# A transformer block's last stage: mask spread from its turned copy, DVE work in another order, gathers issued ahead

### Which function is being tuned?

```python
# after layer 0 (attention and a mixture of experts with a shared expert):
x = x + tanh(g_xattn[1]) * L1_xattn(layernorm(x), ctx, patch_lens, W_in, b_in, g_res, g_init)
x = x + tanh(g_ffn[1]) * L1_ffn(layernorm(x), router_w, router_b, expert_w, expert_b)

def L1_ffn(h, router_w, router_b, expert_w, expert_b):
    logits = einsum('bsh,eh->bse', h, router_w) + router_b
    _, top = top_k(softmax(logits), 2)                       # 2 of 8 experts
    mask = one_hot(top, 8).sum(axis=-2)                      # 0 or 1 for each token and expert
    return einsum('bse,ehd,bsd->bsh', mask, expert_w, h) + einsum('bse,eh->bsh', mask, expert_b)
```

### What was edited?

On GpSimd the gathers run further ahead: 4 are issued at the start, then 2 in each of the first eight steps, then 3 in every 4 steps, at the end of a step; the add waits once for the gathers of four tiles. On PE the mask of a tile is transposed first in its step, and the spread uses the transposed, copied mask: 8 matmuls that contract 32 rows each, with a 0/1 selector (own_row), on two row groups in turn; W_in's product (mix) comes right ahead of the expert products. ACT copies the turned mask first in its step. On DVE the additions and statistics come first, then the choice of experts with the mask, then the weighting.

```diff
--- before.py
+++ after.py
@@ -119,7 +119,7 @@
     LAGS = 6
     REGION = NT * P + P
     SPARE = NS - NT
-    AHEAD = 3
+    AHEAD = 4
 
     with ExitStack() as ctx:
         def sb(name, shape, dt=F32):
@@ -134,10 +134,10 @@
         CV = sb("CV", [P, NT * D])
         VALL = sb("VALL", [P, NT * D])
 
-        CW = [P, P, P, P, E, E, NS, 1, SEQ, TURN * E]
+        CW = [P, P, P, P, E, E, NS, 1, SEQ, TURN * E, 1]
         CO = [sum(CW[:i]) for i in range(len(CW))]
         cst = sb("cst", [P, sum(CW)])
-        identf, upper, ones, decay, exp_no, exp_no8, tile_start, patch_no, place_no, regions = (
+        identf, upper, ones, decay, exp_no, exp_no8, tile_start, patch_no, place_no, regions, row_no = (
             cst[:, o:o + w] for o, w in zip(CO, CW))
         ident16 = sb("ident16", [P, P], F16)
         halfneg = sb("halfneg", [P, 1])
@@ -272,6 +272,7 @@
         picked = sb("picked", [P, 2, 2, E], F16)
         mask1 = sb("mask1", [P, 2, 3 * 32], F16)
         mask1T = sb("mask1T", [3 * 32, 2, P], BF16)
+        own_row = sb("own_row", [P, E], BF16)
         z = vp.rearrange("p s b h c -> p s (b h c)").rearrange("p s (e t) -> p s e t", e=E)
 
         ROWS = E * REGION + SPARE * P
@@ -597,7 +598,7 @@
             def gather(t):
                 pool.indirect_dma_start(out=XN2[:, t, 0:D], out_offset=None, in_=sorted_y,
                                         in_offset=bass.IndirectOffsetOnAxis(ap=places[:, t:t + 1], axis=0))\
-                    .then_inc(y_in[t % 4], 16)
+                    .then_inc(y_in[t // 4 % 4], 16)
 
             pool.wait_ge(places_known, 1)
             for done in stored:
@@ -605,14 +606,16 @@
             for t in range(AHEAD):
                 gather(t)
 
+            def gathered(x):
+
+                return min(AHEAD + 2 * x, AHEAD + 2 * NC + max(x - NC, 0) * 3 // 4, NT)
+
             def last_step(stage):
                 x, v, f, a = (stage(i) for i in (0, 2, 4, 6))
                 if x:
-                    if x.t + AHEAD < NT:
-                        gather(x.t + AHEAD)
                     if x.slot == 0:
                         pool.wait_ge(S["h_added"], Tile(x.quad).done())
-                    pool.wait_ge(y_in[x.slot], 16 * (x.quad + 1))
+                        pool.wait_ge(y_in[x.quad % 4], 64 * (x.quad // 4 + 1))
                     pool.tensor_tensor(X[:, x.cols(D)], X[:, x.cols(D)], XN2[:, x.t, 0:D], ALU.add)\
                         .then_inc(S["l_x2"], 1)
                 if v or a:
@@ -643,6 +646,9 @@
                         pool.wait_ge(S["c_put"], Tile(f.quad).done())
                     pool.tensor_tensor(X[:, f.cols(D)], X[:, f.cols(D)], DP[:, f.cols(D)], ALU.add)\
                         .then_inc(S["l_added"], 1)
+                if x:
+                    for t in range(gathered(x.t), gathered(x.t + 1)):
+                        gather(t)
 
             walk_flat(NT, 12, last_step)
 
@@ -812,6 +818,10 @@
 
             def last_step(stage):
                 l, f, n, b, m = (stage(i) for i in (3, 4, 7, 8, 10))
+                if m:
+                    act.wait_ge(S["l_summed"], m.freed())
+                    act.wait_ge(S["l_mask_turned"], m.done())
+                    nc.scalar.copy(mask1T[:, m.par, :], bank16(0)[0:3 * 32, 512:512 + P]).then_inc(S["l_mask_kept"], 1)
                 if l:
 
                     act.wait_ge(S["l_hnT_done"], l.freed())
@@ -832,10 +842,6 @@
                         act.wait_ge(S["l_masked"], b.freed(back=4))
                     act.wait_ge(S["l_xnT_done"], b.done())
                     nc.scalar.copy(xnT4[:, b.slot, :], PS[:, 2, 0:P]).then_inc(S["l_xnT_kept"], 1)
-                if m:
-                    act.wait_ge(S["l_summed"], m.freed())
-                    act.wait_ge(S["l_mask_turned"], m.done())
-                    nc.scalar.copy(mask1T[:, m.par, :], bank16(0)[0:3 * 32, 512:512 + P]).then_inc(S["l_mask_kept"], 1)
 
             walk(act, NT, 12, last_step, early=filling)
 
@@ -1094,6 +1100,7 @@
 
             def split_router_bias():
 
+                dve.tensor_scalar(own_row[:], exp_no, row_no, None, ALU.is_equal)
                 dve.memset(rbs[:], 0.0).then_inc(bias_ready, 1)
                 dve.tensor_scalar(rb1[:], rb1[:], 1.0 / 32, None, ALU.mult).then_inc(bias_ready, 1)
                 dve.wait_ge(bias_ready, 2)
@@ -1216,35 +1223,48 @@
 
             def last_step(stage):
                 w, a, r, m, o = (stage(i) for i in (1, 6, 9, 10, 12))
-                if w:
-                    dve.wait_ge(S["l_x2"], w.done())
-                    dve.bn_stats(st[:, w.par, :], X[:, w.cols(D)]).then_inc(S["l_stats"], 1)
                 if a:
                     dve.wait_ge(S["l_added"], a.done())
                     dve.wait_ge(S["l_mixed"], a.done())
                     dve.tensor_tensor(X[:, a.cols(D)], PS[:, 1, 0:D], X[:, a.cols(D)], ALU.add).then_inc(S["l_x3"], 1)
                 if w:
-                    dve.wait_ge(S["l_shifts"], w.freed())
-                    dve.wait_ge(S["l_stats"], w.done())
-                    dve.nop(nofuse=True)
-                    dve.bn_aggr(mm[:, w.par, 0, :], st[:, w.par, :]).then_inc(S["l_moments"], 1)
+                    dve.wait_ge(S["l_x2"], w.done())
+                    dve.bn_stats(st[:, w.par, :], X[:, w.cols(D)]).then_inc(S["l_stats"], 1)
                 if a:
                     dve.wait_ge(S["l_x3"], a.done())
                     dve.nop(nofuse=True)
                     dve.bn_stats(str_[:, a.par, :], X[:, a.cols(D)]).then_inc(S["l_stats2"], 1)
                 if r:
+                    both = [P, 2, E]
+                    copies = [P, 3 * 32 // E, E]
                     dve.wait_ge(S["l_routed"], r.done())
                     dve.nop(nofuse=True)
                     dve.max(mx8[:, r.par, :], PS[:, 3, 0:E]).then_inc(S["l_choice"], 1)
+                if w:
+                    dve.wait_ge(S["l_shifts"], w.freed())
+                    dve.wait_ge(S["l_stats"], w.done())
+                    dve.nop(nofuse=True)
+                    dve.bn_aggr(mm[:, w.par, 0, :], st[:, w.par, :]).then_inc(S["l_moments"], 1)
+                if r:
+                    dve.wait_ge(S["l_choice"], r.done(4, 0))
+                    dve.nop(nofuse=True)
+                    dve.max_index(ix8[:, r.par, :], mx8[:, r.par, :], PS[:, 3, 0:E]).then_inc(S["l_choice"], 1)
                 if a:
                     dve.wait_ge(S["l_shifts"], a.freed() + 4)
                     dve.wait_ge(S["l_stats2"], a.done())
                     dve.nop(nofuse=True)
                     dve.bn_aggr(mm[:, a.par, 1, :], str_[:, a.par, :]).then_inc(S["l_moments2"], 1)
                 if r:
-                    dve.wait_ge(S["l_choice"], r.done(4, 0))
-                    dve.nop(nofuse=True)
-                    dve.max_index(ix8[:, r.par, :], mx8[:, r.par, :], PS[:, 3, 0:E]).then_inc(S["l_choice"], 1)
+                    dve.wait_ge(S["l_choice"], r.done(4, 1))
+                    dve.tensor_tensor(picked[:, r.par], exp_no.unsqueeze(1).to_broadcast(both),
+                                      ix8[:, r.par, 0:2].unsqueeze(2).to_broadcast(both), ALU.is_equal)\
+                        .then_inc(S["l_choice"], 1)
+                if r:
+                    dve.wait_ge(S["l_mask_turned"], r.freed())
+                    dve.wait_ge(S["l_choice"], r.done(4, 2))
+                    dve.tensor_tensor(mask1[:, r.par, :].rearrange("p (c e) -> p c e", e=E),
+                                      picked[:, r.par, 0:1, :].to_broadcast(copies),
+                                      picked[:, r.par, 1:2, :].to_broadcast(copies), ALU.add).then_inc(S["l_choice"], 1)
                 if m:
 
                     dve.wait_ge(S["l_spread"], m.done())
@@ -1252,24 +1272,10 @@
                     dve.tensor_tensor(z[:, m.par], PS[:, 4:6, :].rearrange("p b (e t) -> p (b e) t", t=P),
                                       xnT4[:, m.slot, :].unsqueeze(1).to_broadcast([P, E, P]), ALU.mult)\
                         .then_inc(S["l_masked"], 1)
-                if r:
-                    both = [P, 2, E]
-                    dve.wait_ge(S["l_choice"], r.done(4, 1))
-                    dve.tensor_tensor(picked[:, r.par], exp_no.unsqueeze(1).to_broadcast(both),
-                                      ix8[:, r.par, 0:2].unsqueeze(2).to_broadcast(both), ALU.is_equal)\
-                        .then_inc(S["l_choice"], 1)
                 if o:
                     dve.wait_ge(S["l_summed"], o.done())
                     dve.tensor_tensor(X[:, o.cols(D)], PS[:, 6 + o.par, 0:D], X[:, o.cols(D)], ALU.add)\
                         .then_inc(S["l_out_ready"], 1)
-                if r:
-                    dve.wait_ge(S["l_mask_turned"], r.freed())
-                    dve.wait_ge(S["l_spread"], r.freed())
-                    dve.wait_ge(S["l_choice"], r.done(4, 2))
-                    copies = [P, 3 * 32 // E, E]
-                    dve.tensor_tensor(mask1[:, r.par, :].rearrange("p (c e) -> p c e", e=E),
```

(47 more changed lines are left out.)

### Where does the old version spend its time?

The page is one execution under the profiler, slowest core; times in us unless marked ns, Lnnn a source line. Parts: engine busy times, 40 slices in busy tenths (PEclk is TensorE's granted clock), DMA queues, the critical chain, the costliest instruction groups (busy, mean ns, idle before and its releaser), DMA issues. The chain is left out here.

```text
span 517.0 us, 20997 instructions
## 1 busy us (share of the span) xinstructions
PE 459.3 (89%) x6894; PEld 360.3 (70%) x6895; DVE 376.2 (73%) x1197; ACT 285.0 (55%) x803; POOL 297.9 (58%) x742
## 2 busy tenths in 40 slices
PE   1789999989998999989597899998998699999998
PEld 0457777766666766756256787886655599888998
DVE  3568999987688988863366855554666588888985
ACT  2358999977787878863422444444424344434431
POOL 4545665575666776755571222226852898888530
PEclk9999999998799999995989999999999699999999
DMA  7920100000000000000023576763100011111001
GB/s 247 405 97 4 35 16 5 5 15 12 6 11 11 11 6 16 8 20 13 22 78 132 166 205 205 212 207 97 36 16 6 17 33 36 41 36 36 27 22 32
DMA packets 27020, 33.61 MB, mean 65 GB/s; under 512 B 5593, under 2 KB 21777, under 8 KB 26449
## 3 DMA queue, kind: packets, MB, share of 16 engines
q0 software_dynamic: 6272, 17.57, 11.2%
q1 hardware_dynamic: 20112, 15.02, 9.0%
q10 hardware_dynamic: 576, 0.26, 0.2%
HBM read 24.82 MB, written 7.86 MB: 63 GB/s over the span
## 5 line engine op out<-in xcount | busy, mean ns | idle before, releaser
L921 DVE TENSOR_REDUCE negm<-PS 128x4 f16<-128x512 f32 x128 | 82.1, 683 | 5.3 <-PE PS L1299 5.0
L671 ACT ACTIVATE pexp<-PS 128x512 f32<-128x512 f32 x128 | 69.3, 593 | 17.8 <-PE PS L1315 16.1
L1630 PE MATMUL PS<-w,vp 128*128 128x128 f32 x512 | 63.3, 277 | 0.0
L1630 PEld LDWEIGHTS PS<-w,vp 128*128 128x128 f32 x512 | 60.5, 194 | 0.0
L578 POOL DMA_DIRECT2D wst<-in_rt_gate_up_dram x40 | 21.5, 539 | 59.3 <-PE PS L1522 58.2
L1328 PE MATMUL PS<-pexp,vp 128*32 128x64 f32 x2048 | 52.3, 234 | 2.1 <-ACT pexp L671 1.5
L1522 PE MATMUL PS<-xsT,wst 128*128 128x128 f32 x320 | 46.0, 287 | 8.6 <-ACT xsT L778 4.6
L1522 PEld LDWEIGHTS PS<-xsT,wst 128*128 128x128 f32 x320 | 38.7, 191 | 15.8 <-ACT xsT L778 11.2
L1328 PEld LDWEIGHTS PS<-pexp,vp 128*32 128x32 f32 x2048 | 35.8, 116 | 17.0 <-issue 8.9
L549 POOL DMA_INDIRECT sorted_x<-VALL,posu x32 | 32.9, 1027 | 14.1 <-issue 7.4
L774 ACT ACTIVATE oS<-PS 128x256 f32<-128x256 f32 x40 | 15.3, 383 | 45.3 <-PE PS L1522 45.3
(11 more groups left out here) (239 smaller groups left out, 1254.1 us busy)
## 6 DMA issues: line engine op xcount, KB each, us to landing
wst<-in_rt_gate_up_dram POOLq DMA_DIRECT2D x40, 256.0 KB, 3.9
xs<-sorted_x SPq DMA_DIRECT2D x40, 64.0 KB, 3.7
sorted_y<-YS SPq DMA_DIRECT2D x40, 64.0 KB, 3.3
qc<-mT SPq DMA_DIRECT2D x128, 1.0 KB
out_dram<-X SPq DMA_DIRECT2D x32, 64.0 KB
X<-in_x_dram SPq DMA_DIRECT2D x1, 1536.0 KB, 8.0
CK<-in_ctx_k_dram SPq DMA_DIRECT2D x1, 1536.0 KB, 11.3
CV<-in_ctx_v_swapped_dram SPq DMA_DIRECT2D x1, 1536.0 KB, 16.4
```

What stands on the lines that cost most here:

```text
L671: nc.scalar.activation(pexp[:, j, :], PS[:, 2 + j % 2, :], ACT.Exp).then_inc(S["exped"], 1)
L921: dve.tensor_reduce(negm[:, a.par, :, j], PS[:, j % 2, :].rearrange("p (g k) -> p g k", g=G), AX.X, ALU.max, negate=True).then_inc(S["maxe ...
L1630: nc.tensor.matmul(PS[:, 6 + y.par, 0:D], z[:, y.par, e, :], w1[:, e * D:e * D + D], start=(e == 0), stop=False)
```

### What were the times without the change?

| | before |
|---|---|
| median of 3 runs | 515.97 us (515.06 to 520.28) |
| profiled execution | 518.69 us, span 517.0 us |
| PE matmul busy | 459.3 us (89%) |
| PE weight load busy | 360.3 us (70%) |
| DVE busy | 376.2 us (73%) |
| GpSimd busy | 297.9 us (58%) |
| ACT busy | 285.0 us (55%) |

### Did it help?

Change in run time: +1.5%.

The changed kernel is slower. Its median is 524.55 us (519.54 to 528.68, 10 runs) against 516.26 us (512.46 to 520.28, 10 runs) for the kernel before; the ratio is 1.015, with a 95% interval of 1.0101 to 1.0199, so 5 to 10 us, clear of the noise. Some executions of either kernel run in a slower state of the clock; the ratios are taken without them, the medians over all executions. The profiled execution of the changed kernel (521.21 us) has a span of 519.5 us. It had less throttling in the earlier stages than the profiled one of before (mean granted clock 0.977 against 0.964), so the spans are not compared; the last stage is.

A forecast was written before the change was run, and what follows sets the result against it. GpSimd was taken to bound the middle of the last stage, with PE and DVE a floor 0.42 us below; 516 less 5 for the gathers and 1 for the spread gave 510 us, range 505.5 to 514.5.

The forecast's parts named there:

- GpSimd bound the middle of the stage: Middle of the last stage, about tiles 9 to 28: GpSimd sets the pace at 3.43 us a tile.
- The gathers would give 5 us: Middle of the last stage: moving gathers forward saves 3.4 us if GpSimd can't bank short steps, 5.7 if it can; 5 taken.
- the floor under GpSimd: Last stage: PE and DVE limit a step to 3.01 us, only 0.42 us below GpSimd's pace.
- The gathers left for those steps: GpSimd's 19 middle steps of the last stage: 11 of 19 gathers remain after the change.
- The start was also called free: Start of the last stage: the extra gathers issued ahead cost nothing seen.
- The DVE order removes no work: DVE in the last stage: the reorder removes no work, and DVE keeps the middle tiles at 3.0 us.
- The 32-row spread would save 1 us in the last tiles: Last ten tiles, where PE binds: paired 32-row matmuls may overlap, at best halving the 0.61 us spread; 1 to 2 us.
- The copy by ScalarE would hide behind the routing and two transposes: Each last-stage step: ACT's mask copy, between turn and spread, is covered by the routing and two transposes.
- The other way out that the forecast named: One mask-to-weighting chain inside a step: DVE waits 0.5 us for the spread in some 20 tiles, 520 us; slower, chance 0.08.

### Why was the prediction wrong?

The forecast was 510 us, 6 us below before; the changed kernel took 524.6 us, 8 us above. The main cause of the loss is a round trip from TensorE to ScalarE and back that the change puts inside every step of the pipeline. TensorE turns the mask at the start of a step, ScalarE copies it out of PSUM, and both the transpose of hn (the tile after its first normalisation; same PSUM bank) and the spread (it reads the copy) wait for that copy. The trip takes 0.86 us from the turn's weight load to the next load behind the wait. TensorE's loads, the turn's own included, went on for 0.45 us of it and stood still for 0.37 to 0.41 us in each step. With the turn moved into the middle of the expert products of the step before, and more buffers for the copy, the wait was gone, the step fell from 3.55 to 3.18 us and the kernel from 524.6 to 512.9 us. With ScalarE's and TensorE's lists put back as before, the 128-row spread among them, and the other two parts of the change kept, it took 515.2 us.

Point by point:

- GpSimd bound the middle of the stage, with 3.43 us a tile, and the new gather schedule takes that bound away: right. With the schedule alone, TensorE's weight loads were busy for 49.24 of 50 us there (45.38 before), and GpSimd for 40.20 (44.63 before).
- The gathers would give 5 us: too much. The steps fell by 0.30 us (3.46 to 3.16) over the dozen tiles concerned, 3.6 us, and the whole kernel by 2 us (ratio 0.9961, 0.9916 to 1.0005). The forecast left GpSimd as the bound in a part of these steps, and it was in none of them: with a gather or without, they took 3.13 to 3.24 us. But the floor under GpSimd was taken as the 3.01 us that the trace showed behind the last gather; in the steps that still admit tiles it is 3.13 us, and what makes up the difference isn't shown. The gathers left for those steps were counted as 11, and the code issues 12. The start was also called free, and the first residual add comes 6.6 us behind the first gather instead of 4.9 us, since it now waits for four gathers. From the first tile's bias product (TensorE's last operation of a tile) to the last tile's it took some 4 us less (97.5 to 93.4), from the first gather on 2.9 us less. How much the later start costs in general is not settled by the traces: the first bias product came 56.6 us behind the first gather instead of 55.3 us, but 55.2 us with the new DVE order added, and the granted clock in that stretch differs.
- The DVE order removes no work and changes nothing: right, 515.4 us without it and 515.2 us with it, and 68.0 and 68.1 us from tile 8's bias product to tile 31's.
- The 32-row spread would save 1 us in the last tiles: wrong. With 128 rows put back in its place the bias products of tiles 8 to 31 took as long, 76.3 us: the last steps were 0.07 us longer (3.06 against 2.99), the middle ones 0.02 us shorter (3.53 against 3.55). Where TensorE does not stand for the copy first, the 32-row spread costs time: with the mask turned early a step late in the stage took 3.17 us, and 3.01 us with the spread and the lists of before. The 8 matmuls may overlap in pairs, but TensorE's loads stand still for 0.17 us before them (0.12 us in the changed kernel). The Trainium skill says in "TensorEngine Tiling (Array Packing)", section Key Properties, that a change of the tiling mode drains the engine; the trace agrees with it, by this gap between 128-row and 32-row loads, which is absent when the spread at the same place has 128 rows.
- The copy by ScalarE would hide behind the routing and two transposes: this is the step that failed. One of those two transposes, that of hn, itself waits for the copy, so only the routing and one transpose were left to hide behind. And the forecast counted the copy alone (0.26 us), while the trip also has 0.37 us from the turn's load to the copy's start and 0.23 us from the copy's end to TensorE's next load. "Perfetto Trace Analysis" of the Trainium skill, in the section on the per-instruction lifecycle, places the propagation of semaphores outside the windows that a profiler reports; the 0.23 us here, in which no engine shows work on this path, fits that, though the trace can't tell how much of them is propagation.
- The other way out that the forecast named, with DVE waiting for the spread for 0.5 us in some 20 tiles and 520 us in all, had the right chain and nearly the right size of the loss (10 us), but the wrong engine. DVE did wait for TensorE, 0.46 us a step, yet for the routing and not for the spread. It was TensorE that stood, and its waits counted, in the last tiles too (2.54 to 2.99 us a step).

The sum that the runs support: the gathers give about 2 us (2.9 in the traces, from the first gather to the last bias product), the DVE order nothing that can be told from zero, and the new lists of TensorE and ScalarE with the 32-row spread cost 10 to 12 us (ratio 0.9944 to 1.015, or 148.6 to 160.4 us from the first gather to the last bias product). That is 8 us more than before. Of the 11.7 us that these lists add between the first and the last bias product (93.4 to 105.1 us), turning the mask early gave 9.4 us back (95.7 us). The other 2.3 us are not taken apart further; the 0.04 to 0.17 us a step at the 32-row spread is a part of them.

### What carries over to other kernels?

When a result of one engine goes out to another and comes back, put a whole step, or at least other work longer than the trip (0.86 us here), between the send and the first wait; count the trip from the first operation to the load behind the wait, not the other engine's operation alone. List which operations wait for it through a shared PSUM bank too: they can't serve as cover. And when a change lifts the bound of one engine, look at the next one's list for waits that the old bound hid, for they can be priced in full from then on: TensorE stood for 0.37 to 0.41 us in each step here, and the steps were 0.39 us longer than with the gathers alone (3.55 against 3.16).

### What did the runs show of the hardware?

A small operation's price is mostly not its own duration: ScalarE's copy of 96x128 elements took 0.26 us and held TensorE's next load until 0.86 us after the turn's. Splitting 8 matmuls of 128 rows into 32-row ones on two row groups in turn bought nothing between 128-row neighbours, where TensorE's loads stood still for 0.17 us ahead of them: with one 128-row transpose the stretch took 0.64 us against 0.60 us in the middle of the stage, and against 0.47 us in its late steps. Only behind a wait of 0.29 us that was there anyway, in the last steps, did it win 0.07 us a step. And TensorE's busy time did not show the waiting: with W_in's product moved into the wait its matmuls count as busy for 50.00 of 50 us, with weight loads waiting 0.18 us a step and a step of 3.33 us, against 3.13 us with the gathers alone.
